# A two-layer sequence kernel on 8 cores: GpSimd adds the two channel slots of the squares of q and k, TensorE sums only over partitions

## The chip, the cores and the metric

One Trainium2 chip, all 8 of its cores. Each core computes four of the 32 output tiles of 128 tokens and no core talks to another. The time is in microseconds of device time of the slowest core. A profile shows the instructions of one execution, here on core 7, whose span (first to last instruction) is 354.8 us. The engines are TensorE (PE, with its weight loads as PEld), VectorE (DVE), ScalarE (ACT), GpSimd (POOL) and SyncE (SP), each with a queue that it works off in order.

## The reference, cut to what matters

Two layers, each with a sequence mixer and an FFN, on x of 2 x 2048 tokens by 256 channels. After each of the four parts a layer norm is taken of x plus what the part returned. The change touches the first mixer:

```python
def _rms(x):
    return x * jax.lax.rsqrt(jnp.mean(x * x, axis=-1, keepdims=True) + EPS)
qkv = _rms(x) @ w_qkv.T
q, k, v = jnp.split(qkv, 3, axis=-1)
q = _rms(q)
k = _rms(k)
w = jnp.exp(k)
kv_cum = jnp.cumsum(w * v, axis=1)
w_cum = jnp.cumsum(w, axis=1)
y = jax.nn.sigmoid(q) * (kv_cum / (w_cum + 1e-06))
uv = y @ w_swiglu.T
u, g = jnp.split(uv, 2, axis=-1)
return x + u * jax.nn.silu(g) @ w_out.T
```

What follows is a low-rank routed FFN (softmax over 6 experts, the top two), a second mixer (projection, a causal convolution of 4 taps, a scan along the tokens, a gate) and a routed FFN of 8 experts with a shared one.

## The kernel before

Each core runs over its whole sequence of 2048 tokens (16 tiles of 128, the first ones zero for cores that own earlier tiles), since both mixers scan along it, and keeps the four tiles it owns for the last parts. Channels lie on the partitions: 256 channels are two slots of 128 (`KD` = 2).

The work is cut into chains, written as Python generators that yield after each step:

- A and B (`chain_a(0)` and `chain_a(1)`): the first mixer. The sequence is cut into 8 pieces of 256 tokens (`AN`); A takes the even ones, B the odd ones, four each.
- L and R (`chain_b(0)`, `chain_b(1)`): the routed FFN of layer 0 and the scan of layer 1, on six units of 2, 2, 4, 4, 2 and 2 tiles; L takes units 0, 2 and 4, R takes 1, 3 and 5. Each unit has two norms.
- H (`chain_h`): the two wide FFNs, one hidden tile after the other.
- T (`chain_t`): the owned tiles of layer 1. W (`chain_w`): loading the weights and splitting each into two f16 parts.

Every engine has one string of letters in `ORDER`, written out by hand or by a planner before the build. `merged` takes the next step of the chain that each letter names, so the string is the order of that engine's queue. `BANKS` gives the PSUM bank of each result in TensorE's order. `AWAKE` names the places where TensorE runs passes over zeros (`keep_awake`, L729) to keep its clock up, 30 of them before the first hidden tile. Waits are on semaphores; a wait at the head of a queue holds everything behind it.

A piece of `chain_a` goes like this. ScalarE squares the tokens (L1077), GpSimd forms the root of their mean (L1691, L1694), VectorE scales (L1451), TensorE turns them (L753), ScalarE and VectorE store the two f16 parts (L1082, L1455). TensorE projects k, q and v into three banks. ScalarE writes the squares of k (L1088) and q (L1093) to `kqv`, a buffer of six slots: k in 0 and 1, v in 2 and 3, q in 4 and 5. TensorE sums them over all channels with a matrix of ones (L815), float32, per piece two matmuls of 256 columns for k and two for q, so that every partition holds the total. ScalarE takes logarithm and exponential (L1101, L1106), VectorE multiplies k and q by the root (L1463), ScalarE takes exponentials (L1111), VectorE forms w v (L1469), scans w and w v over the tokens (L1480, L1482) and multiplies the denominators (L1489). ScalarE inverts by logarithm and exponential (L1117, L1121), GpSimd multiplies (L1699), and y is stored in two f16 parts (L1127 on ScalarE, L1702 on GpSimd).

In chain H each hidden tile goes: TensorE projects g and u, ScalarE takes silu of g (`sg`, L1147), VectorE multiplies by u (L1502), ScalarE writes the high part `hTh` (L1156), GpSimd the low part `hTl` (L1711), TensorE sums both down (L719, L724). `sg` has two places (`SR` = 2) and is given free by L1711. In L and R GpSimd's `root` (L1676, L1679, L1684) forms the reciprocal root of a variance between VectorE's aggregate (L1326) and its scaling (L1332).

Of the kernel before, what the change touches and what calls it, by code (L numbers as in the profile page):

```python
# [22 lines left out]
ALU = mybir.AluOpType  # L23
ACT = mybir.ActivationFunctionType
# [7 lines left out]
P = 128  # L32
# [8 lines left out]
AN = AT * P  # L41
# [6 lines left out]
KD = D // P  # L48
# [69 lines left out]
def selections():  # L118
# [13 lines left out]
    for p in range(P):  # L132
# [6 lines left out]


ORDER = {
    "PE": ("BABAAAAAAAABBBBBBBHHHHHHAHAAAHHAHAAAAHHHHHHHHHHHHHHHHHHHBHHHBHBBBHHHBHBHHHHHHBHHHHLLBLHHHHLHHHAHHHHH"
           "AAAHAAALHHHHLHAHALLHHHHHBHHHHLBBLBBBLLBBBRLRHRHHRHHHRLRHHRHRHHHHLLHHHHHRHHRRHHRHHHRHHHHHHHHHHHHHHHRH"
           "HLLHLRRHHLHHLLHHLHHLLBHHAHHHHAAAAAAAABLBBLBBLBBBRRLRRLHRHHHHRHRHHHHHRRHLHHHHHHHHLLRRHHHRHHHHRRHHHHHH"
           "HHHHHHRHHHHHRHHRLLHLHHHHHHLHHHHHHHHHTTHHHHTTLTLTTTTLLTTTTRRRRLLTTLRLRLHRHRHTHHHHHHHHRTRRHHRHHLHRHHHH"
           "HLHHHHHHHHHHLRHHHHHHHHHHHHRRHHHHHHHHHTHHHTHTTTHTHTTHHTTTTHHHHHHTTHHHHHHHHHHHHHHHHTHHHHHHHTHHHHHHHHHH"
           "HHHHHHHHHHHHHHHHHHHHHHHHHHHHHHHHHHHHH"),
    "ACT": ("BAWBAWWWAAWWAABABWWABWAABWABABHHWHAWHWHWAAHBBAAHBAHHBHHHHHHHBAWWAAHHBHWLHAHBWHHAHLBBHLBHHAWHHWHBHAAH"
           "BLBWWLBBAAHWHLHBWWHAWLBLRABLLLLBBHRLBBALRALHLLLHRLRHLHLHBBHLRHHHHBHLRRRARLALRHHRHRHBRHHHRLRRRHHRRRLH"
           "RRRRLHHLHLHHBHALAAAARAALLBBLLBABRABALLRHLLHRHHRLLLHLHHLHLLHRBLLBLBHHRBRHHRRHLRHRRRHRHHRRRHHRRRLHRRHH"  # L150
           "LHRHRLHHHHHHHTTLTTTTTLTRTTLRRLTTRLLRLLLHLLHHRTHHLTHLLHRLRRHRLRLRLRHRLHHRHRRHRHLLRRLHRHHHRRRRHHHHHTTH"
           "THTTTTTTTHHHTTHHHHHHHTHHHHHTHHHHHHHHHHHHHHHH"),
    "DVE": ("BWAWAWWWBWWAAAAAAAAWBWBWBBAHWAHBBBWBWWHAAHAWHAAHHBHWABAALLWLHLHWLHHWWLLLLABHLBLLBBHBBLALWHLLBLHBLWLW"
           "RRRLLLAABLHWHBLWWRWAWLAARAHLALLABBRLRLRRLRBRLRLRLRRLLRLRRHRBLHBBRRLBLRBHRLRLLHHLLLLLRLLRLRRLLLHRLLRR"
           "LRRHRRHRLLRLHRHRRBALLLLLHLRRLRLRRLLRLLRLRRRRHLRHLLLLLABLLRRRRRLRRAARAAAAALALLLBBRRLRRBRRRRLRRLRHRRLB"
           "LRLLHHLRLRRRRBLHRRLHBBRBLLLLLHLLRHRLRRLRHRRLRRRRHRLHLRLLLHRLRLRRRHRLRLHLLRRLLLLRLHRLLRHRHRLLTTRRRTLT"
           "RTTLRLLTLTTTLRTRRRRTRTRRRRRRRTTRLLLLRRTRTLHTRTHTRLTTTTTTTLTTTLHLLLLLRHRRLRHRRHLRRHRLRRHHLHLRHHLLLHLR"
           "LHHLRLHHLRRRRRRHRHRRLRRRHTTHTTHTTHTTTHHTTTTTTTHTHHHHTTTTTHTTTHTTTTTTTTTHHHHHHHHHHHHHHHHHHTTTT"),
    "POOL": ("BAAAAHHBHBHHBHHHALHHAHAHHHHHBLBBRLHHHRHRHBHAHBHAHLHHABHHHLHHLRAAHRHHRHBHBHHHHLHHHHHHHRTLTTTLTRRHHHHH"
           "HHHHHHHTTTTHTHTHHHHHHHHHHHHHHT"),  # L160
    "SP": "BAWWWWWWWWABWLWBWALLWWWRWLLARRLRBRRLLLLRRRLRRLLRRLLRRTT",
}
BANKS = ("2345673235675423657342326573426573426545245242424572364732462626572356723646456457243653526473562"
         "5625467235764325746237654234746274653723462562573264376474637542736573472637423675432674563267236"
         "4726547265742657342653452643742563742753456732456273562735436754362754375643276345764253674253645"
         "72634572346573246573246573246573")
# [66 lines left out]
KS, VS, QS = slice(0, KD), slice(KD, 2 * KD), slice(2 * KD, 3 * KD)  # L233
# [49 lines left out]
def two_postnorm_layers(nc, x, wpack, small, sel_in, ident_in, out):  # L283
    banks = Banks(BANKS)
    hidden_first, hidden_full = hidden_tiles()

    with ExitStack() as ctx:
        def sb(name, shape, dt=F32):
            return ctx.enter_context(nc.sbuf_tensor(name, shape, dt))
# [4 lines left out]
        def both(name, per):  # L294
            return [Signal(sem, f"{name}{s}", per) for s in range(SETS)]
# [13 lines left out]
        ones = sb("ones", [P, 1])  # L309
# [9 lines left out]
        kqv = sb("kqv", [P, 6, N])  # L319
# [389 lines left out]
        def _(pe):  # L709
# [959 lines left out]
        def _(pool):  # L1669
# [156 lines left out]
```

## Time and profile before

| | |
|---|---|
| runs of the kernel before | 357.44, 378.6 and 391.37 us, median 378.6 |
| profiled execution | 356.89 us |
| its span, by core | 348.8 to 354.8 us |
| TensorE busy | 332.1 us, 94% of the span |
| VectorE busy | 296.7 us, 84% |
| ScalarE busy | 269.6 us, 76% |
| GpSimd busy | 125.0 us, 35%, 160 instructions |
| TensorE's mean granted clock, by core | 0.976 to 0.996 |

The busy share is an average over stages. The 2.1 us between the profiled execution's time and its span lie outside the instructions. The chain that ended last is followed back from the last instruction, at each step to whatever released it; an engine that is busy but not on it could be slower there without moving the end.

### The profile page before, as it was taken

To read this page: it belongs to the slowest core of one execution; us is meant where nothing else is said; L and a number is where in the kernel's file an instruction comes from. 1 tells how busy PE (TensorE), PEld (TensorE's weight loads), DVE (VectorE), ACT (ScalarE), POOL (GpSimd) and SP (SyncE) were. 2 spreads that over 40 slices of the span, in tenths; PEclk is the share of its full clock that TensorE was granted. 3 is DMA by queue.
4 is the path that set the end of the run, shared out by engine and by line. 5 is a ranking of instruction groups with operands and counts; after the bars stand their busy time and mean duration, and the time that the engine had idled before them with its cause. 6 is when DMAs were issued, how large, how long until landed. Compare 5 with 4: busy or idle time off the path is not lost.

```text
span 354.7 us, 7106 instructions; the slowest of 8 cores (348.8 to 354.8 us)
## 1 busy us (share of the span) xinstructions
PE 332.1 (94%) x2512; PEld 236.6 (67%) x2514; DVE 296.7 (84%) x805; ACT 269.6 (76%) x519; POOL 125.0 (35%) x160
## 2 busy tenths in 40 slices
PE   8999999999979999999999997879987999999984
PEld 3767888886756575566877753556955766567971
DVE  4789987788978859978989999985998989697753
ACT  4899979899978987795488868976753998974462
POOL 2014453547112472714422335111362322235334
PEclk9999999999999999999999998996999999999999
DMA  6992045843230040110050013001002010000010
GB/s 146 317 322 85 0 130 143 196 164 108 59 91 0 2 118 3 24 38 0 3 115 5 0 31 90 1 2 30 2 15 47 1 31 0 2 1 2 2 48 15
DMA packets 24955, 21.17 MB, mean 60 GB/s; under 512 B 17832, under 2 KB 23464, under 8 KB 24408
## 3 DMA queue, kind: packets, MB, share of 16 engines
q1 hardware_dynamic: 24920, 20.72, 21.9%
q8 instruction: 20, 0.33, 0.4%
q14 instruction: 15, 0.12, 0.1%
HBM read 15.99 MB, written 0.52 MB: 47 GB/s over the span
## 4 chain that ended last, share of the span: by engine, by line
PE 58%; DVE 20%; ACT 8%; DMA 5%; issue 5%; POOL 3%; SPq 0%; POOLq 0%; DVEq 0%; ACTq 0%
PE bank L719 11%; PE bank L712 10%; PE bank L714 10%; PE bank L713 10%; PE bank L724 7%; DMA xTl<-X 2%; ACT L1054 2%; PE bank L729 2%; PE bank L815 2%; DVE X L1549 2%; DVE tok L1332 2%; DVE bn L1319 2%; DMA pj<-in_wpack_dram 2%; DVE kqv L1482 2%; PE bank L977 2%
## 5 line engine op out<-in xcount | busy, mean ns | idle before, releaser
L1711 POOL TENSOR_TENSOR hTl<-sg,hTh 128x256 f16<-128x256 f32 (+5 forms) x76 | 65.2, 860 | 141.2 <-ACT hTh L1156 140.8
L1054 ACT ACT_TABLE_LOAD x44 | 56.5, 1283 | 0.8
L712 PE MATMUL bank<-yTh,Wh 128*128 128x256 f16 (+1 forms) x180 | 56.7, 315 | 0.3 <-ACT partsT L1163 0.3
L713 PE MATMUL bank<-yTl,Wh 128*128 128x256 f16 (+1 forms) x180 | 56.6, 314 | 0.0
L714 PE MATMUL bank<-yTh,Wl 128*128 128x256 f16 (+1 forms) x180 | 56.5, 314 | 0.0
L1147 ACT ACTIVATE sg<-bank 128x256 f32<-128x256 f32 (+5 forms) x76 | 32.3, 426 | 23.8 <-POOL hTl L1711 13.3
L719 PE MATMUL bank<-Wh,hTh 128*128 128x256 f16 (+1 forms) x184 | 44.8, 275 | 3.1 <-ACT hTh L1156 3.1
L719 PE MATMUL bank<-Wl,hTh 128*128 128x256 f16 (+1 forms) x184 | 44.7, 274 | 0.0
L1549 DVE SCALAR_TENSOR_TENSOR X<-pj,sm,X 128x256 f32<-128x256 f32 (+1 forms) x72 | 42.3, 596 | 2.5 <-ACT X L1217 2.0
L1502 DVE SCALAR_TENSOR_TENSOR sg<-bank,sg 128x256 f32<-128x256 f32 (+5 forms) x76 | 35.6, 472 | 10.2 <-ACT sg L1147 6.9
L1156 ACT ACTIVATE hTh<-sg 128x256 f16<-128x256 f32 (+5 forms) x76 | 34.5, 455 | 6.4 <-DVE sg L1511 3.8
L724 PE MATMUL bank<-Wh,hTl 128*128 128x256 f16 (+1 forms) x184 | 33.3, 277 | 1.3 <-POOL hTl L1711 0.8
L712 PE MATMUL bank<-drive,Wh 128*128 128x384 f16 (+3 forms) x120 | 30.2, 273 | 0.0
L714 PE MATMUL bank<-drive,Wl 128*128 128x384 f16 (+3 forms) x120 | 30.2, 273 | 0.0
L713 PE MATMUL bank<-drive,Wh 128*128 128x384 f16 (+3 forms) x120 | 30.2, 273 | 0.0
L1699 POOL TENSOR_TENSOR kqv<-kqv 128x512 f32<-128x512 f32 x8 | 10.5, 1315 | 42.6 <-ACT kqv L1121 42.6
L719 PEld LDWEIGHTS bank<-Wh,hTh 128*128 128x128 f16 (+1 forms) x184 | 18.0, 98 | 8.9 <-ACT hTh L1156 4.6
L714 PEld LDWEIGHTS bank<-yTh,Wl 128*128 128x128 f16 x180 | 18.0, 100 | 8.8
L712 PEld LDWEIGHTS bank<-yTh,Wh 128*128 128x128 f16 x180 | 18.0, 100 | 8.6 <-issue 0.8
L1594 DVE TENSOR_TENSOR_SCAN drive<-pj,carry,drive 128x256 f32<-128x256 f32 (+1 forms) x24 | 23.0, 960 | 0.4
L724 PEld LDWEIGHTS bank<-Wh,hTl 128*128 128x128 f16 (+1 forms) x184 | 17.4, 99 | 8.9 <-POOL hTl L1711 4.6
L713 PEld LDWEIGHTS bank<-yTl,Wh 128*128 128x128 f16 x180 | 18.1, 100 | 7.6
(206 smaller groups left out, 869.2 us busy)
## 6 DMA issues: line engine op xcount, KB each, us to landing
xa<-in_x_dram SPq DMA_DIRECT2D x8, 256.0 KB, 4.4
mine_y<-in_wpack_dram SPq DMA_DIRECT2D x2, 1024.0 KB, 10.3
pj<-in_wpack_dram SPq DMA_DIRECT2D x1, 1024.0 KB, 8.2
X<-in_wpack_dram SPq DMA_DIRECT2D x1, 1024.0 KB, 10.7
tok<-in_x_dram SPq DMA_DIRECT2D x4, 256.0 KB, 7.0
tok<-in_x_dram SPq DMA_DIRECT2D x2, 512.0 KB, 4.5
drive<-in_wpack_dram SPq DMA_DIRECT2D x1, 1014.0 KB, 13.0
pj<-in_wpack_dram SPq DMA_DIRECT2D x1, 896.0 KB, 10.2
```

The costliest lines, as they stand in the source:

```text
L712: pe.matmul(dst, lhs[0], rhs[0], start=first, stop=False, skip_group_check=True)
L713: pe.matmul(dst, lhs[0], rhs[1], start=False, stop=False, skip_group_check=True)
L714: return pe.matmul(dst, lhs[1], rhs[0], start=False, stop=last, skip_group_check=True)
L719: pe.matmul(dst, lhs, rhs, start=first, stop=False, skip_group_check=True)
L724: return pe.matmul(dst, lhs, rhs, start=False, stop=last, skip_group_check=True)
L1054: act.preload_act_table_set(functions)
L1147: act.activation(place[0:m], g[0:m, 0:cols], ACT.Silu, scale=IWS).then_inc(silu_ok, 1)
L1156: act.activation(hTh[0:m, n % HR, 0:cols], sg_of(which, u, i)[0][0:m], ACT.Copy).then_inc(h_hi, 1)
L1502: dve.scalar_tensor_tensor(out=h, in0=hidden_bank(which, u, i, "u")[0:m, 0:cols], scalar=IWS, in1=h, op0=ALU.mult, op1=ALU.mult).then_inc( ...
L1549: ins = dve.scalar_tensor_tensor(out=v, in0=pj[s][:, j, k:k + n], scalar=smc("conv_w", j * DCONV + k, 1), in1=v, op0=ALU.mult, op1=ALU.add)
L1594: dve.tensor_tensor_scan(f, pj[s][:, j, HIST:HIST + n], f, carry1[:, j:j + 1], ALU.mult, ALU.add).then_inc(scan_ok[s].sem, 1)
L1711: pool.tensor_tensor(hTl[0:m, n % HR, 0:cols], sg_of(which, u, i)[0][0:m], hTh[0:m, n % HR, 0:cols], ALU.subtract).then_inc(h_lo, 1)
```

## The change

TensorE no longer sums the two channel slots. GpSimd adds slot 1 to slot 0 of the squares, in place, once for k and once for q, each 128 partitions by 256 tokens of float32 per slot. A new semaphore, `sq_sum`, tells TensorE, which now runs one matmul for k and one for q per piece. A piece has two more steps in GpSimd's part of `chain_a`, between the root of the tokens' mean and the product that makes y; GpSimd's order has 146 letters in place of 130. The orders of all engines and the banks are written anew, with the same number of letters for the other engines.

An add reads 256 elements on each partition from either slot; the squares, the norm and the product L1699 run over both slots at once, 512 elements.

```diff
 ORDER = {
-    "PE": ("BABAAAAAAAABBBBBBBHHHHHHAHAAAHHAHAAAAHHHHHHHHHHHHHHHHHHHBHHHBHBBBHHHBHBHHHHHHBHHHHLLBLHHHHLHHHAHHHHH"
+    "PE": ("BAAAAAABAAABBBBBBBHHHHHAHAAAAHHHHAAAAHHHHHHHHHHHHHHHHHHHBHHBHHBBBHHHHHHBHHHHHHHHHHLLBLBBLHHHHAHHHHHHH"
...
-    "POOL": ("BAAAAHHBHBHHBHHHALHHAHAHHHHHBLBBRLHHHRHRHBHAHBHAHLHHABHHHLHHLRAAHRHHRHBHBHHHHLHHHHHHHRTLTTTLTRRHHHHH"
-             "HHHHHHHTTTTHTHTHHHHHHHHHHHHHHT"),
...
+    "POOL": ("BAAABBAAAHAHABHBHHBHHHBALHHHBAAHHHHAHABLBBRLHBBHHRHRHBHAHBHAHHLHBHAHHLHHLAARBBAAHRHHRHBHBHHHHLHHHHHH"
+             "HRTLTTTLTRRHHHHHHHHHHHTTHTTHTHTHHHHHHHHHHHHHHT"),
...
         sq_in = both("sq_in", 2)
+        sq_sum = both("sq_sum", 2)
...
-                    dst = claim(("A", h, "sumsq", 0), (sq_in[s].sem, sq_in[s].at(c, 1)))
+                    dst = claim(("A", h, "sumsq", 0), (sq_sum[s].sem, sq_sum[s].at(c, 1)))
                     for q, slots in enumerate((KS, QS)):
                         if q:
-                            pe.wait_ge(sq_in[s].sem, sq_in[s].at(c, q + 1))
-                        for k in range(KD):
-                            mm = pe.matmul(dst[:, q * AN:(q + 1) * AN], ones[:].to_broadcast([P, P]),
-                                           kqv[:, slots.start + k, cols], start=k == 0, stop=k == KD - 1)
+                            pe.wait_ge(sq_sum[s].sem, sq_sum[s].at(c, q + 1))
+                        mm = pe.matmul(dst[:, q * AN:(q + 1) * AN], ones[:].to_broadcast([P, P]),
+                                       kqv[:, slots.start, cols], start=True, stop=True)
                         if q:
                             mm.then_inc(a_full[s].sem, 1)
                         yield
...
+                    for j, slots in enumerate((KS, QS)):
+                        v = kqv[:, slots.start, cols]
+                        pool.wait_ge(sq_in[s].sem, sq_in[s].at(c, j + 1))
+                        pool.tensor_tensor(v, v, kqv[:, slots.start + 1, cols], ALU.add).then_inc(sq_sum[s].sem, 1)
+                        yield
```

## Rows read from the trace of the kernel before

**Rows 1.** The page: busy time of each engine, and the chain by engine.

```profile
PE 332.1 (94%) x2512; PEld 236.6 (67%) x2514; DVE 296.7 (84%) x805; ACT 269.6 (76%) x519; POOL 125.0 (35%) x160
...
PE 58%; DVE 20%; ACT 8%; DMA 5%; issue 5%; POOL 3%; SPq 0%; POOLq 0%; DVEq 0%; ACTq 0%
```

**Rows 2.** Core 7 by stretch: length; busy PE, PEld, DVE, ACT, POOL; clock; DMA.

```profile
90.00:105.00 15.00, 12.97 (x99) 10.13 (x97) 15.00 (x25) 12.44 (x21) 2.40 (x2) 1.00 0.36 82
...
135.00:150.00 15.00, 15.00 (x86) 8.18 (x84) 14.76 (x38) 10.44 (x24) 5.84 (x8) 1.00 0.01 2
...
180.00:195.00 15.00, 15.00 (x100) 10.59 (x100) 14.10 (x39) 12.27 (x21) 3.19 (x3) 1.00 0.28 54
```

**Rows 3.** The chain in order of time, start-up to piece 2: start, us, what.

```profile
19.26 1.89 PE bank L815 x8
...
21.14 7.88 PE bank L729 x30
...
39.78 1.74 PE bank L815 x8
```

**Rows 4.** L815 on TensorE: its group (busy, mean ns), and two blocks by start.

```profile
L815 PE MATMUL bank<-kqv,ones 128*128 128x256 f32 x64 | 15.7, 384 | 0.0
...
62.30 1.04 PE L815 MATMUL bank<-kqv,ones 128*128 128x256 f32 x4
...
99.92 1.96 PE L815 MATMUL bank<-kqv,ones 128*128 128x256 f32 x8
```

**Rows 5.** The chain in order of time, 45 to 106 us.

```profile
51.88 0.60 ACT aTh L1082
...
81.65 0.42 DVE X L1538
...
88.47 0.73 DVE tok L1332 x2
...
100.14 4.96 DMA xTl<-X
```

**Rows 6.** The chain in order of time, unit 3's first norm.

```profile
178.43 0.29 DVE mv L1326 x3
...
178.79 0.83 POOL stat L1676
...
180.79 1.38 DVE tok L1332 x4
```

**Rows 7.** Two-input operations: groups with mean ns; then min/median/max ns by line.

```profile
L1711 POOL TENSOR_TENSOR hTl<-sg,hTh 128x256 f16<-128x256 f32 x32 | 26.2, 820 | 55.1 <-ACT hTh L1156 54.9
...
L1699 POOL TENSOR_TENSOR kqv<-kqv x8: 1272/1274/1455, 24.9 to 216.7; 128x512 f32<-128x512 f32 x8
...
L1489 DVE SCALAR_TENSOR_TENSOR kqv<-kqv x8: 677/682/691, 22.8 to 213.4; 128x512 f32<-128x512 f32 x8
```

**Rows 8.** ScalarE's q squares (L1093) of pieces 1 and 6, by start.

```profile
19.16 0.58 ACT L1093 ACTIVATE kqv<-bank 128x512 f32<-128x512 f32 x1
...
177.63 0.60 ACT L1093 ACTIVATE kqv<-bank 128x512 f32<-128x512 f32 x1 [0.18 <-PE bank L714]
```

**Rows 9.** GpSimd's queue before 89 us: start, us, instruction, idle before it.

```profile
73.35 0.67 POOL L1711 TENSOR_TENSOR hTl<-sg,hTh 128x256 f16<-128x256 f32 x1 [2.41 <-ACT hTh L1156]
...
79.99 1.38 POOL L1711 TENSOR_TENSOR hTl<-sg,hTh 128x256 f16<-128x256 f32 x1 [0.17 <-ACT hTh L1156]
...
88.14 0.20 POOL L1684 TENSOR_TENSOR stat<-stat,sm 128x2 f32<-128x2 f32 x1
```

**Rows 10.** Who waited for whom: us, times, longest.

```profile
POOL hTl L1711 <- ACT hTh L1156: 143.1, 63, 12.1
...
ACT sg L1147 <- POOL hTl L1711: 12.3, 13, 1.4
```

**Rows 11.** Columns of rows 2, 243 to 246 us: core 7, then core 4.

```profile
243.00:246.00 3.00, 3.00 (x11) 1.44 (x10) 2.49 (x5) 1.55 (x3) 0.67 (x1) 0.50 0.01 2
...
243.00:246.00 3.00, 2.88 (x27) 2.32 (x25) 2.92 (x19) 2.97 (x6) 0.68 (x1) 1.00 0.00 0
```

More of the change, by code:

```diff
@@ L141 @@
 ORDER = {
-    "PE": ("BABAAAAAAAABBBBBBBHHHHHHAHAAAHHAHAAAAHHHHHHHHHHHHHHHHHHHBHHHBHBBBHHHBHBHHHHHHBHHHHLLBLHHHHLHHHAHHHHH"
[L143 to L146, printed above, removed]
-           "HHHHHHHHHHHHHHHHHHHHHHHHHHHHHHHHHHHHH"),
@@ L148 @@
[L148 to L158, printed above, removed]
@@ L159 @@
-    "POOL": ("BAAAAHHBHBHHBHHHALHHAHAHHHHHBLBBRLHHHRHRHBHAHBHAHLHHABHHHLHHLRAAHRHHRHBHBHHHHLHHHHHHHRTLTTTLTRRHHHHH"
-           "HHHHHHHTTTTHTHTHHHHHHHHHHHHHHT"),
-    "SP": "BAWWWWWWWWABWLWBWALLWWWRWLLARRLRBRRLLLLRRRLRRLLRRLLRRTT",
-}
[L163 to L166, printed above, removed]
+    "PE": ("BAAAAAABAAABBBBBBBHHHHHAHAAAAHHHHAAAAHHHHHHHHHHHHHHHHHHBHHBHHBBBHHHHHHBHHHHHHHHHHLLBLBBLHHHHAHHHHHHH"
+           "AHAAAAHHHHLALAAHHLLHHHHBHHBHBLLBBBBLBBLHHRRHRHLRHHHHRHRLHHRRHHHHHLLHHHHHHRRHHRRHHHRHHHHHHHHHHHHHRHHH"
+           "HHLLHLRRHLLHHLHLHHHLLAHHBHHHHAAAAAABAABBBBBLLLBBRRRLRLRHHHHHHRRHHHHRHRHLHHHHHHHHLLHRRHRHHHHRRHHHHHHH"
+           "HHHHHHRHHHHHRHRLHLHHHLHHHLHHHHHHHHHTTHHHHHLTTTTLTLLTTTTTTRRRRLLTTLRLRHHLRRHTHHHHHHHHRTRRHHHHHRLHHHHR"
+           "HHLHHHHHHHHHHHLRHHHHHHHHHRRHHHHHHHHHHTHHHTHTHTTTTHTTHHTTTHHHHHHTTHHHHHHHHHHHHHHHHTHHHHHHHTHHHHHHHHHH"
+           "HHHHHHHHHHHHHHHHHHHHHHHHHHHHHHHHHHHHH"),
@@ new lines @@
+    "ACT": ("BAWWAWBWAAWWAABBAWAWBWAABWAABBHHWHAWWAWHHAHBBAAHBAHHBHHHHHHHBAWABAHHWHWLHHBAHHWAHLBLBWBHHHWAHHWHHBAH"
+           "ABBLWLBBAAHWWHLHBWWHALBBRLLLBBHLLRABABRLALHLLHLLRHLRHHLLBHBRLHHHHBHALRLLRRARHRHRRHHHRBHRRRRHLHRHRRHH"
+           "LRRRLHHLRLHHHBALAAAABRBALLLABRLBAALBALLRHLLLRHHRHHLLHHLHLLHBRLLBLBHHRBRHHRRHLRHRRRHRHRHRRHHRRRHLRRHH"
+           "LHHRLRHHHHHHHTTTTTLTLTTRTTLRRLTTRLLRLHLLHHRTLHHTLLLHLHRRLRHRRLRLLHRLHHRRHHRRRHHLRRLLRHHHRRRRHHHHHTTH"
+           "TTTTTTHTTHHHTTHHHHHHHTHHHTHHHHHHHHHHHHHHHHHH"),
@@ new lines @@
+    "DVE": ("WBAWAWBWWWWAAAAAAAAWBWBWBBAHWABBBHWBWWHAHWAAHAAHWHBHABAAWLLLHLHWLHWHWLLLLLALLBLBHBLBLBHWAHBWHBLBLLLW"
+           "RRLRLALBHRLWLABWWWWAHRALAALBBAARHLRLRRLRLRLRLRLRRLRLRLLRBHBBRHLBRRBRHBLLRLRHLHLLRLLRLLLRLLHRLRLLLRRH"
+           "RRLRLRHHRLRLLRRBHRALHLLLRLLLRLRLLRLLRLRRRLRRHRHLLLLRLBALLRRRRRLRRAARAAALAALARLRLBBRLRBRRRRLRRLRRHRLB"
+           "LRLLHHLRLRRRRLHBRRLHBBRBLLLLLHLLRHRLRRLRHRRLRRRHRRLHLRLLLRLRLHRRRRHRLHLRLLLRLLRLLHLRLRHRHRLLTTRRRTTL"
+           "RTTLRLLTLTTTLRTRRRRTRTRRRRRRRTTRLLLLRRTRTLHTRTHRTLTTLTTTTTTTTLHLLLLLHHRRRRHLHRLRRLRLRHHRRRHHHLLLRHLL"
+           "RLLLHHHLRRRHRLRRRHRRRRHHRTTHTTTTHHTTTHHTTTTTTTHTHTTTTTHTHTHTTTTTTTTTTHHHHHHHHHHHHHHHHHHHHTTTT"),
@@ new lines @@
+    "POOL": ("BAAABBAAAHAHABHBHHBHHHBALHHHBAAHHHHAHABLBBRLHBBHHRHRHBHAHBHAHHLHBHAHHLHHLAARBBAAHRHHRHBHBHHHHLHHHHHH"
+           "HRTLTTTLTRRHHHHHHHHHHHTTHTTHTHTHHHHHHHHHHHHHHT"),
+    "SP": "BWAWWWWWWWAWBLWWWALLWARWBWLLRRLRRRBLLLLLRRRRRLLRRLLRRTT",
+}
+BANKS = ("2345673234564723546273236524376524376536756756767624536254365656725674262353537657453236425376432"
+         "5325736542367453267453672454343654372565437437437263526636253467352435637256372654372654367562765"
+         "4275342753274532674536734572367253467425376452374365243652754326754362735674236457345726435726452"
+         "37427276537427653427653427653427")
```

## The prediction

> **What bounds the kernel now.** I read the shares of busy time first [rows 1]: TensorE is busy for 94% of the span, VectorE for 84%, GpSimd for 35%. Read alone, that says that any microsecond taken from TensorE comes off the time. The chain that ended last says less: 58% of it lies on TensorE, 20% on VectorE [rows 1]. The table by stretch [rows 2] shows how they alternate: TensorE is full in 135 to 150 us; in 90 to 105 us VectorE is full (15.00 of 15) and TensorE idles for 2 us; in 180 to 195 us TensorE is full and VectorE nearly (14.10). So for each edit the question is on which engine the chain runs at that moment.
>
> The sums of squares (L815) run eight times, once per piece of 256 tokens, and hold 15.7 us of TensorE [rows 4]. Three of them are on the chain: pieces 0 and 1 at start-up (piece 1 from 19.3 us) and piece 2 from 39.8 us [rows 3]. Piece 3 comes from 62.3 us, piece 5 from 99.9 [rows 4], pieces 6 and 7 behind squares that end after 178 us [rows 8]; none of these is on it. The chain leaves TensorE for ScalarE at 51.9 us, is on VectorE from 81.65 us and ends this stage in the DMA of xTl at 105 us [rows 5]; then it is mostly TensorE, in matmuls with no L815 among them, until about 170 us; around 180 us it goes between VectorE and GpSimd [rows 6].
>
> **What the change takes from TensorE.** Per piece four matmuls become two. The profile records each float32 matmul twice, 64 records for 32 [rows 4]. A block of four (8 records) holds 1.74 us of the chain [rows 3], so one matmul is 0.435 us, a piece saves 0.87 us and the kernel 7.0 us.
>
> **What it adds.** Two GpSimd adds per piece, 16 in all, in place. The squares have 512 elements per partition, but an add takes 256 of them from each slot, so its form is 128x256, float32. Nearest rows: GpSimd's subtraction L1711 at 128x256 takes 0.67 us undisturbed [rows 9] and 0.82 on average [rows 7]; its product L1699 at 128x512 takes 1.27 [rows 7]. An add of float32 to float32 at 256 is not in the trace. Below it lies half of L1699, 0.64 us, above it the stretched mean, 0.82. I take 0.70: 11.2 us over the kernel, on an engine that is busy 125 us [rows 1]. The q sum now waits for both adds, one behind the other, before its one matmul.
>
> A rule on who else pays. VectorE's L1489 reads two SBUF tensors and takes 677 to 691 ns whatever runs beside it, while GpSimd's L1699 goes from 1272 to 1455 [rows 7]. The Trainium skill (GPSIMD Engine Reference, Specifications) has GpSimd share its SBUF interfaces with VectorE, with contention when a VectorE instruction has two SBUF inputs; the trace agrees, and it is GpSimd that stretches. The same page (Engine selection) sends an elementwise add to VectorE, GpSimd being about twice as slow. By that, 16 adds of about 0.35 us (half of L1489) would go to the engine that is full from 90 to 105 us, in place of 0.70 on one that has room: by the page the change puts them on the wrong engine, by rows 2 on the right one.
>
> **Piece by piece, against the profiled execution's 356.9 us** (its span 354.8 and 2.1 around it).
>
> Pieces 0 and 1: piece 1's q squares end at 19.74 us [rows 8], its block ends at 21.14, and there the 30 idle passes start that keep TensorE's clock up [rows 3]. They fill TensorE until 29.0, so all later work hangs on when they begin. After the change the k add is done by then, the q add runs 19.75 to 20.45, its matmul ends near 20.9. The new ScalarE order puts the q squares one step earlier, which can give more. -0.4 us, between 0 and -1.1 (projections done at 19.1 and two matmuls).
>
> Piece 2: its block ends at 41.5 and ScalarE goes on at once, on the chain. Both adds fit ahead of TensorE's arrival at 39.8. -0.9 us, at worst 0.
>
> Pieces 3 and 4: TensorE is nearly full around them but the chain is on ScalarE and then on VectorE. 0.87 each is between nothing and all of it; I take half, -0.9 us, between 0 and -1.7.
>
> GpSimd's queue before 88.3 us [rows 9]: there it works almost without a gap, and the last item, the root of unit 0's second norm, ends at 88.34, just ahead of the VectorE instruction that needs it at 88.47 [rows 5]. The new order puts both adds of piece 4 ahead of it (hTl of tile 14, k add, hTl 15, q add, y of piece 3, then the roots). That is 1.4 us less what gaps it finds. +0.3 us, between 0 and +1.4.
>
> Piece 5: its block runs from 99.92 [rows 4] for 1.96 us; add and matmul after the q squares take less, but the chain is in the DMA of xTl then [rows 5]: 0.
>
> Piece 6: the new GpSimd order is root of unit 2's second norm, k add, q add, root of unit 3's first norm. The q squares run from 177.63 to 178.23 [rows 8], so the q add ends near 179.0. The root of unit 3 started at 178.79, right behind VectorE's aggregate, and VectorE waited for its result until 180.79 [rows 6]. Now it starts at 179.0: +0.2 us, between 0 and +0.7 should the squares come late. Nothing covers it: the new VectorE order keeps aggregate, half and norm together there, and GpSimd's idle time ahead of that root is the time in which the squares are not done either.
>
> Piece 7: its sum is no longer than before, and the chain is VectorE's queue: 0.
>
> The new orders: 132 of TensorE's 537 letters differ, 203 of VectorE's 593. I decoded them into steps. When piece 5's sum is done, TensorE has done 75 steps of the FFN chain in the old order and 73 in the new; at the transposes of pieces 6 and 7, 126 in both. So no step is pulled out of the full stretch behind 105 us; what is won upstream can only shift it. I price the merging itself at 0, between -2 and +2.
>
> Sum: -0.4 - 0.9 - 0.9 + 0.3 + 0.2 = -1.7 us, so 355.2 us. The ends: 356.9 - 3.7 - 2 = 351.2 and 356.9 + 2.1 + 2 = 361.0.
>
> **Rivals.** (a) TensorE is the bound after all. For it: 94% busy, 15.00 of 15 in two stretches [rows 2]. Against it: the chain passes L815 on three pieces only. All six pieces behind the idle passes give 6 x 0.87 = 5.2, with start-up 5.6: 351.3 us; with 2 us from the merging 349.3.
>
> (b) Slower: GpSimd's queue holds the FFN up. Each hidden tile goes from ScalarE to GpSimd (L1711) to TensorE, and ScalarE's next silu waits for it too. An add at the head of that queue holds an hTl behind it for its 0.7 us and for as long as its squares are missing, say one more ScalarE instruction of 0.6. Ten adds of pieces 2 to 6 at 1.3 are 13, less 5.2 saved: +7.8, 364.7 us. For it: ScalarE already waits 12.3 us in 13 waits for hTl [rows 10]. Against it: GpSimd waits 143.1 us in 63 waits for hTh [rows 10], 2.3 us each, more than such an add. It decides where an hTl is ready before the squares ahead of it in the queue.
>
> (c) The clock. In 243 to 246 us core 7 runs at half clock (0.50) with TensorE counted busy all along, core 4 at full clock [rows 11]; their spans are 354.8 and 348.8. The time is that of the slowest core, so a shift of a microsecond in the stretch before can move it with no work changed: towards 350 if no core dips, by about +3 us if start-up dips as well, where TensorE now waits for adds.
>
> **Chances.** The sum 0.56; (a) 0.24; (b) 0.10; (c) 0.10. About 2%, 7.1 us, is what a measurement of this kernel can tell from no change: faster is under 349.8, slower over 364.0. Faster is the far third of (a) and most of (c)'s good half: 0.16. Slower is (b), and 0.04 for a second dip on top of a bad merging: 0.14. Within 2%: 0.70. The likeliest case's own range is 351 to 361; with (a) and (b) 348 to 365. The three runs shown lie at 357.4, 378.6 and 391.4 us, a scatter with the work unchanged; the profiled execution stands at its bottom, 21.7 us under the median, and my number is for an execution like it. The upper end, 377, leaves room for a time taken from among such runs.
>
> **What would show it.** L815 has 32 records and half its busy time. A 128x256 add of kqv stands 16 times at 0.65 to 0.8 us; GpSimd is busy about 136 us. The idle passes start some 0.4 us earlier. Unit 3's first root starts 0.2 to 0.3 us behind its aggregate. The end of the xTl wait (105.1 us) comes 1.5 to 2.5 us earlier, and from there to 170 us nothing changes but the start. I am wrong if it comes 4 us earlier or more and the end moves with it (then (a)), or if ScalarE's waits for hTl grow from 12 to over 20 us (then (b)).

## The result, and the profile after

The changed kernel takes 352.0 us in the median. Its ratio to the kernel before is 0.9849, 95% interval [0.9808, 0.989]; taken again beside other runs of the kernel before it is 0.9892 [0.9841, 0.9943]. The forecast was 355.2 us, a ratio of 0.995. The profiled execution takes 351.51 us, with a span of 349.3 us on core 3. Executions in which a whole die ran for long at a lower clock (397.0 us, one of the four here) are left out of the ratios and of the table below.

The page of the changed kernel, core 3, the lines of [rows 1]:

```profile
PE 324.2 (93%) x2482; PEld 227.0 (65%) x2482; DVE 297.1 (85%) x805; ACT 268.7 (77%) x519; POOL 136.9 (39%) x176
...
DVE 35%; PE 29%; ACT 16%; issue 9%; POOL 6%; DMA 3%; SPq 1%; POOLq 0%; DVEq 0%; ACTq 0%
```

TensorE is busy 7.9 us less, GpSimd 11.9 us more (the two pages are of two cores with different clocks). The chain, 58% on TensorE before, is 29% there now and 35% on VectorE: the chain is one path through one core, and its shares alone say little on which engine is the bound.

The sums and the adds, in the groups by line and in the view of L1700 (duration min/median/max in ns, then whom it waited for and who waited for it), changed kernel, core 3:

```profile
L1700 POOL TENSOR_TENSOR kqv<-kqv 128x256 f32<-128x256 f32 x16 | 13.1, 828 | 26.4 <-ACT kqv L1088 24.7 <-ACT kqv L1093 1.7
...
L815 PE MATMUL bank<-kqv,ones 128*128 128x256 f32 x32 | 8.5, 384 | 0.0
```

```profile
L1700 POOL TENSOR_TENSOR kqv<-kqv x16: 722/732/1282, 15.0 to 181.9; 128x256 f32<-128x256 f32 x16
...
who waited for it (us, times):
  PEld bank L815: 0.3, 1
```

L815 has 32 records and 8.5 us against 15.7 [rows 4]. An add takes 0.73 us in the median, 0.83 on average. TensorE waited for adds 0.3 us in the whole kernel (core 3; 0.8 at most on any core).

Where the 5 us went shows only when one looks at all cores. The view by core, kernel before and then the changed one:

```profile
core 0: 353.3 us, clock 0.983
core 1: 354.4 us, clock 0.983
core 2: 354.7 us, clock 0.979
core 3: 349.3 us, clock 0.992
core 4: 348.8 us, clock 0.996
core 5: 351.9 us, clock 0.988
core 6: 349.9 us, clock 0.988
core 7: 354.8 us, clock 0.976
```

```profile
core 0: 347.8 us, clock 0.996
core 1: 348.8 us, clock 0.995
core 2: 348.3 us, clock 0.992
core 3: 349.3 us, clock 0.991
core 4: 348.7 us, clock 0.992
core 5: 347.9 us, clock 1.000
core 6: 348.1 us, clock 0.999
core 7: 349.1 us, clock 0.995
```

The slowest core gained 5.5 us, but cores with nearly full clock only 0.9 (348.8 on core 4 before, 347.9 on core 5 after). The table by stretch says where the clock fell. The largest loss is at 240 us. It is the kernel before in 240 to 246 us, cores 0, 4 and 7 in this order; the third number from the right is the granted clock:

```profile
240.00:246.00 6.00, 6.00 (x25) 3.79 (x25) 3.72 (x8) 3.55 (x7) 0.67 (x1) 0.52 0.11 22
...
240.00:246.00 6.00, 5.82 (x50) 4.74 (x51) 5.89 (x27) 5.38 (x10) 1.35 (x2) 1.00 0.00 0
...
240.00:246.00 6.00, 5.87 (x21) 2.89 (x22) 4.12 (x8) 3.42 (x6) 1.62 (x2) 0.60 0.21 44
```

Cores 1, 2 and 5 stand at 0.53, 0.55 and 0.60, cores 3 and 6 at 1.00. So five of the eight are near half clock: TensorE is busy nearly all along, with some half as many matmuls as on core 4. The same stretch of the changed kernel, cores 3 and 4, of which core 4 is the worst of all eight:

```profile
240.00:246.00 6.00, 5.67 (x50) 4.48 (x49) 5.89 (x25) 5.37 (x11) 1.68 (x2) 1.00 0.01 3
...
240.00:246.00 6.00, 6.00 (x54) 5.31 (x53) 5.18 (x22) 5.20 (x9) 0.90 (x2) 0.96 0.00 0
```

Cores 2 and 4 do fall in the changed kernel, but earlier and for a shorter time: core 4 stands at 0.52 in 237 to 240 us and at 0.91 in the next three. This is one execution. In the profiled execution of e12, the same kernel again, five of eight cores fall there (0, 1, 3, 5 and 7, at 0.52 to 0.68 in 237 to 240 us), four of them for as short a time and core 1 for twice as long. So what the changed kernel has is mostly shorter dips, not none.

The stretch at 240 us is not all of it. A core's clock loss is its span times one less its mean clock, 8.5 us on core 7 of before, and that stretch holds 3.4 of it. Core 7 of the kernel before also loses 2.9 us in 18 to 36 us and 1.7 in 216 to 222:

```profile
24.00:27.00 3.00, 3.00 (x13) 1.20 (x11) 2.26 (x3) 2.97 (x6) 1.33 (x2) 0.81 0.96 323
...
216.00:219.00 3.00, 2.14 (x9) 0.94 (x8) 2.93 (x5) 2.97 (x6) 1.68 (x2) 0.72 0.52 118
219.00:222.00 3.00, 3.00 (x17) 1.89 (x16) 3.00 (x8) 1.93 (x5) 2.80 (x3) 0.71 0.00 0
```

Core 6 shares the first dip (cores 2 and 3 for about 3 us of it), cores 0 and 2 the second. In the profiled execution of the changed kernel all eight cores stand at 1.00 in 18 to 36 and in 213 to 222 us.

Two theories stood against each other. Theory T: TensorE's time is the bound and the saved matmuls came out nearly in full (rival (a)). Theory C: the work itself gains about what the sum said, and the rest is clock (rival (c)).

### The profile page after: what moved, and what is told of

Its sections match the earlier page's. It is cut to its first block, busy times and chain, and to the rows that moved or that the text cites. A ratio compares the mean times of both kernels' runs of the same rounds, so it can differ in the third digit from the quotient of the medians.

```text
span 349.3 us, 7060 instructions; the slowest of 8 cores (347.8 to 349.3 us)
## 1 busy us (share of the span) xinstructions
PE 324.2 (93%) x2482; PEld 227.0 (65%) x2482; DVE 297.1 (85%) x805; ACT 268.7 (77%) x519; POOL 136.9 (39%) x176
## 4 chain that ended last, share of the span: by engine, by line
DVE 35%; PE 29%; ACT 16%; issue 9%; POOL 6%; DMA 3%; SPq 1%; POOLq 0%; DVEq 0%; ACTq 0%
DVE X L1549 6%; PE bank L720 6%; PE bank L713 5%; PE bank L715 5%; PE bank L714 5%; ACT L1054 4%; PE bank L725 3%; DVE kqv L1482 3%; DVE sg L1502 3%; DMA X<-in_wpack_dram 2%; DVE Wl L1417 2%; DVE drive L1594 2%; DVE bn L1319 2%; DVE kqv L1463 2%; DVE tok L1332 2%
## 5 line engine op out<-in xcount | busy, mean ns | idle before, releaser
L1716 POOL TENSOR_TENSOR hTl<-sg,hTh 128x256 f16<-128x256 f32 (+5 forms) x76 | 63.8, 841 | 122.4 <-ACT hTh L1156 122.0
L713 PE MATMUL bank<-yTh,Wh 128*128 128x256 f16 (+1 forms) x180 | 55.5, 308 | 1.6 <-DVE drive L1588 1.3
L715 PE MATMUL bank<-yTh,Wl 128*128 128x256 f16 (+1 forms) x180 | 55.4, 308 | 0.0
L714 PE MATMUL bank<-yTl,Wh 128*128 128x256 f16 (+1 forms) x180 | 55.4, 308 | 0.0
L1594 DVE TENSOR_TENSOR_SCAN drive<-pj,carry,drive 128x256 f32<-128x256 f32 (+1 forms) x24 | 24.5, 1023 | 0.3
L1700 POOL TENSOR_TENSOR kqv<-kqv 128x256 f32<-128x256 f32 x16 | 13.1, 828 | 26.4 <-ACT kqv L1088 24.7
```

The source lines that it names most:

```text
L713: pe.matmul(dst, lhs[0], rhs[0], start=first, stop=False, skip_group_check=True)
L714: pe.matmul(dst, lhs[0], rhs[1], start=False, stop=False, skip_group_check=True)
L715: return pe.matmul(dst, lhs[1], rhs[0], start=False, stop=last, skip_group_check=True)
L1594: dve.tensor_tensor_scan(f, pj[s][:, j, HIST:HIST + n], f, carry1[:, j:j + 1], ALU.mult, ALU.add).then_inc(scan_ok[s].sem, 1)
L1716: pool.tensor_tensor(hTl[0:m, n % HR, 0:cols], sg_of(which, u, i)[0][0:m], hTh[0:m, n % HR, 0:cols], ALU.subtract).then_inc(h_lo, 1)
```

## The experiments

Each kernel was timed in five rounds beside the kernel before. Every execution that enters a ratio also gives span and mean granted clock for each core. From these the table has two more numbers: the median span of the cores whose clock was 0.996 or more ("full clock"), and the share of cores below 0.988. The last column is the median, over executions, of the slowest core's span.

| kernel | ratio, 95% interval | full clock, us (cores) | below 0.988 | slowest, us |
|---|---|---|---|---|
| before | 1 | 348.8 (179 of 688) | 47% | 354.8 |
| changed (both series) | 0.9849 [0.9808, 0.989], 0.9892 [0.9841, 0.9943] | 347.8 (24 of 64) | 3% | 350.0 |
| e1: new orders, old work | 1.0012 [0.9987, 1.0038] | 351.6 (26 of 96) | 9% | 354.8 |
| e2: old orders, new work | 1.0141 [1.0096, 1.0185] | 353.8 (13 of 32) | 47% | 359.4 |
| e3: changed, matmuls kept | 1.0014 [0.9984, 1.0044] | 351.7 (24 of 80) | 18% | 355.1 |
| e4: before, 8 passes more | 0.995 [0.9924, 0.9976] | 349.3 (41 of 96) | 10% | 352.8 |
| e5: changed, +3.5 us in pieces 0, 1 | 0.9964 [0.9932, 0.9996] | 349.2 (21 of 96) | 27% | 353.1 |
| e6: the same in pieces 3, 4 | 1.0003 [0.9976, 1.003] | 351.2 (43 of 96) | 5% | 354.6 |
| e7: the same in pieces 6, 7 | 0.9979 [0.9947, 1.0011] | 350.6 (37 of 96) | 4% | 353.0 |
| e8: changed, 8 passes more | 0.989 [0.9845, 0.9934] | 348.4 (34 of 48) | 2% | 350.1 |
| e9b: old orders, short sums, no adds | 0.9954 [0.9927, 0.9981] | 347.8 (22 of 88) | 49% | 353.4 |
| e10b: new orders, no adds | 0.9859 [0.982, 0.9897] | 347.7 (11 of 40) | 0% | 350.1 |
| e11: e9b with idle adds that wait | 1.0089 [1.006, 1.0118] | 353.2 (23 of 80) | 33% | 358.2 |
| e13: e9b, 8 passes more | 0.9879 [0.9853, 0.9906] | 348.3 (28 of 48) | 2% | 350.5 |
| e14: e9b with idle adds, no wait | 1.0088 [1.0058, 1.0119] | 352.6 (19 of 64) | 44% | 357.5 |
| e15: e2 with the new GpSimd order | 1.0366 [1.0332, 1.04] | 361.2 (1 of 40) | 75% | 367.7 |

**The change in its parts.** e1 is the kernel before with the new orders and banks (GpSimd's without the letters of the adds).

```diff
-ORDER, BANKS of before
+ORDER, BANKS of the changed kernel, without the 16 letters of the adds
```

> The new orders and banks with the old work: four matmuls per piece, no adds (GpSimd's new order without the 16 letters of the adds). Theory 1 (the gain is the merging, above all that it shifts the idle stretch of TensorE before 240 us, so that the half-clock stretch behind it is shorter or absent): 352 to 353.5 us, ratio 0.985 to 0.99. Theory 2 (the gain is TensorE's 7 us): at or above the kernel before, ratio 0.998 to 1.005. By my sum, in which merging is worth nothing and the matmuls 1.7 us: ratio 1.00.

e2 has the changed code under the old orders; I put the adds into GpSimd's old order myself, each near the place that it has in the new one.

```diff
-ORDER, BANKS of the changed kernel
+ORDER, BANKS of before, with 16 letters for the adds in "POOL"
```

> The change of the work alone: adds on GpSimd and half the matmuls, with the old orders of TensorE, ScalarE, VectorE and SyncE, the old banks, and the adds put into GpSimd's old order each just ahead of where its sum is needed. Theory 1 (merging and clock): ratio 0.995 to 1.005, the half-clock stretch near 240 us still there. Theory 2 (TensorE's work): 351.5 to 353, ratio 0.985 to 0.99. My sum: -1.7 us, ratio 0.995.

e3 is the changed kernel with two matmuls for each sum again, of which the last one counts.

```diff
+for k in (1, 0):
     mm = pe.matmul(dst[:, q * AN:(q + 1) * AN], ones[:].to_broadcast([P, P]),
-                   kqv[:, slots.start, cols], start=True, stop=True)
+                   kqv[:, slots.start + k, cols], start=True, stop=True)
```

> The kernel after with TensorE's work put back: two float32 matmuls per sum again, the first over slot 1 and overwritten by the second, so 7.0 us of TensorE return while adds, waits and orders stay. Theory 1 (clock and merging): within 1.5 us of the kernel after, ratio to before 0.985 to 0.99. Theory 2 (TensorE's work): +5 us, ratio 0.999 to 1.0.

Measured: 1.0012, 1.0141 and 1.0014. New orders alone bring nothing, new work alone costs 1.4%, both together gain 1.1 to 1.5%. In e2 TensorE waits for adds; the view of L1700 of e2, core 5:

```profile
L1700 POOL TENSOR_TENSOR kqv<-kqv x16: 719/830/1566, 13.9 to 189.2; 128x256 f32<-128x256 f32 x16
...
who waited for it (us, times):
  PEld bank L815: 7.0, 11
  PE bank L815: 3.5, 7
```

By e3, 7.0 us put back on TensorE cost 1.65% of 356.9 us against 0.9849, some 5.9 us, which looks like theory T. But the full-clock column says 3.9 (351.7 less 347.8), and 18% of e3's cores fall below 0.988 where 3% of the changed kernel's do. A ratio alone mixes the two.

e1 comes out at 1.0012 for a like reason. On a core at full clock the new orders with the old work are 2.8 us slower than before (351.6 against 348.8), yet the slowest core ends at the same 354.8: a core loses 2.7 us of clock on average in place of 4.2, and 9% of the cores are below 0.988 in place of 47%. So the lesser loss of clock comes with the new orders, and the shorter sums are worth 3.9 us in these orders. The change's 1.0 us at full clock is the sum of both, 2.8 lost and 3.8 won.

**The clock.** e4 puts eight passes over zeros in front of unit 3's first dt, where the kernel before drops to half clock; e8 does so in the changed kernel.

```diff
-         ('B', 3, 'dtp', 0, 0): 1, ('B', 5, 'h112', 0, 0): 2, ('H', 1, 1, 3, 'cw'): 1}
+         ('B', 3, 'dtp', 0, 0): 1, ('B', 3, 'dt', 0, 0): 8, ('B', 5, 'h112', 0, 0): 2, ('H', 1, 1, 3, 'cw'): 1}
```

> The kernel before with one entry more in AWAKE: 8 passes over zeros (1.7 us) ahead of the wait for unit 3's step sizes, where TensorE idled from 238.3 to 240.1 us on core 7. Nothing else is changed. Theory 1 (the clock): the half-clock stretch of 6.8 us near 241 us goes from the cores that had it, 352.5 to 354.5 us, ratio 0.987 to 0.994. Theory 2 (TensorE's work): passes add to TensorE's work and the time stays or grows, ratio 1.0 to 1.005.

> The kernel after with the 8 idle passes ahead of unit 3's step sizes, as in the experiment on the kernel before. The clock theory: the half-clock stretch of 3.4 us that two cores of the kernel after still had near 237 us goes, the slowest core with it: -0.5 to -1.5 us, ratio 0.981 to 0.984. If that stretch costs nothing any more: 0.985, or a little more for the passes.

Measured: 0.995 and 0.989. In e4 the share of cores below 0.988 falls from 47% to 10% and the slowest core gains 2.0 us, although the passes cost a core at full clock 0.5. In the changed kernel they bring nothing: the slowest core ends at 350.1 us against 350.0, a core at full clock 0.6 later.

**Where TensorE's time counts.** In e5, e6 and e7 the changed kernel runs each sum's matmul three times in two of the pieces, 8 matmuls of 0.435 us, 3.5 us more.

```diff
+for _ in range(3 if h in (0, 1) else 1):    # (3, 4) in e6, (6, 7) in e7
     mm = pe.matmul(dst[:, q * AN:(q + 1) * AN], ones[:].to_broadcast([P, P]),
```

> The kernel after with each sum's matmul run three times in place of once for pieces 0 and 1 only (same result): 8 matmuls, 3.5 us of TensorE, all ahead of the 30 idle passes. Fully on the path: +3.5 us over the kernel after, ratio to before 0.995. By my steps (saving at start-up worth 0.4 of the 1.7 us there): a quarter, +0.8 us, ratio 0.987.

> The same for pieces 3 and 4 only, 3.5 us of TensorE between 60 and 85 us, where the chain of before ran on ScalarE and VectorE. TensorE is the bound in spite of that: +3.5 us, ratio 0.995. By my step (half): +1.7 us, ratio 0.990. The chain is right that TensorE is off it: 0, ratio 0.985.

> The same for pieces 6 and 7 only, 3.5 us of TensorE between 177 and 186 us, where the chain ran on VectorE. By my step (nothing): ratio 0.985. TensorE is the bound: +3.5 us, ratio 0.995.

Measured: 0.9964, 1.0003 and 0.9979. Against 0.9849, which was taken on another occasion, that is 4.1, 5.5 and 4.6 us (2.6, 4.0 and 3.1 against 0.9892). At full clock it is 1.4, 3.4 and 2.8 us of the 3.5, and 27% of e5's cores are below 0.988. So time added in pieces 3, 4, 6 and 7 counts nearly in full, also where the chain before ran elsewhere.

**Time taken away in the old orders.** The reverse need not hold. e9b has the old orders and only the shorter sums. e10b is the changed kernel without the adds. Both leave slot 1 out of every sum of squares and so compute something else; so do e11, e13 and e14 below. They serve for their time alone. The edit of e10b, against the changed kernel:

```diff
-pool.tensor_tensor(v, v, kqv[:, slots.start + 1, cols], ALU.add).then_inc(sq_sum[s].sem, 1)
...
-                            pe.wait_ge(sq_sum[s].sem, sq_sum[s].at(c, q + 1))
+                            pe.wait_ge(sq_in[s].sem, sq_in[s].at(c, q + 1))
```

> The orders and banks of before; each sum over the partitions keeps one matmul in place of two, and there are no adds: the matmul reads slot 0 of ScalarE's squares alone, so slot 1 is left out of every sum of squares. Nothing waits for an add and GpSimd's queue is that of before. Theory 1, the adds eat the saving in the old orders (1.009 with adds that TensorE doesn't wait for, 1.014 with those in use), by the time and the waits that they bring to GpSimd's queue: without them 0.982 to 0.988, about 351 us. Theory 2, in the old orders TensorE's time isn't worth anything there, and only orders made for the shorter sums bring it out: 0.995 to 1.005.

> The changed kernel without its 16 adds; the matmul reads slot 0 of ScalarE's squares alone, so slot 1 is left out of every sum of squares. By theory 1 the new orders place the adds where GpSimd idles, so they cost nothing and the ratio is that of the changed kernel, 0.985 to 0.989, within 0.4%. If the 13 us of GpSimd's adds still hold something up in the new orders, it is 0.975 to 0.980.

Measured: 0.9954 and 0.9859. Halving the sums in the old orders gives 1.6 us by the ratio (0.46% of 356.9) and 1.0 us at full clock, out of 7.0. So theory T fails in the old orders; in the new ones the same matmuls are worth 3.9 (e3). Half the cores still fall to low clock (49%), so the shorter sums alone do not mend it. e10b and the changed kernel cannot be told apart: 347.7 and 347.8 us at full clock, so the 16 adds cost nothing in the new orders that these runs resolve.

e12 ran the changed kernel once more; its ratio stands in the table.

> The changed kernel as it is, beside the same runs of the kernel before as the three others, so that the differences to it are taken on one chip: ratio 0.985, 0.981 to 0.989. No theory parts here.

**The decisive one.** e13 is e9b with the eight passes of e4, so it has neither the new orders nor the adds.

> The orders and banks of before, one matmul for each sum, no adds (slot 1 is left out of every sum of squares), and eight passes over zeros ahead of the first dt of unit 3, the place where TensorE's clock fell to half in the kernel before. By the clock theory the shorter sums give 1.0 us on a core at full clock and the passes cost 0.5 there; what falls away is the half clock near 240 us, 2 us or more of the slowest core: ratio 0.985 to 0.990, cores mostly above clock 0.990, spans 348 to 351 us. By the rival that the changed kernel's gain comes from TensorE's time brought out by its orders, it stays at 0.993 to 0.997, like the shorter sums alone (0.9954).

Measured: 0.9879 [0.9853, 0.9906], which overlaps both series of the changed kernel. The view by core of e13:

```profile
core 0: 348.0 us, clock 0.999
...
core 2: 349.7 us, clock 0.991
...
core 4: 348.1 us, clock 1.000
core 5: 350.3 us, clock 0.992
...
core 7: 348.4 us, clock 0.997
```

All eight cores are at clock 1.00 in 240 to 246 us now; the three with the least clock (2, 3 and 5) fall at 213 to 219 us. Against e9b a core at full clock is 0.5 us slower and the slowest core 2.9 us faster, with 2% of the cores below 0.988 in place of 49%. Shorter sums plus a clock that seldom falls at 240 us make the time of the changed kernel, without its orders: theory C holds as the account of the gain over the kernel before. It shows that mending this stretch is enough; that the changed kernel gains by the same stretch alone it does not show, since its profiled execution lacks the two earlier dips as well.

**Why the adds cost 5 us in the old orders.** e11 and e14 are e9b with 16 additions of zeros, 128x256, on GpSimd at e2's places; nobody reads them. In e11 each waits for ScalarE's squares as the real one does, in e14 for nothing. e15 is e2 with GpSimd's order taken from the changed kernel.

```diff
+pool.wait_ge(sq_in[s].sem, sq_in[s].at(c, j + 1))     # e11 only
+pool.tensor_tensor(junk[:], zero[:].to_broadcast([P, AN]), zero[:].to_broadcast([P, AN]), ALU.add)
```

> The orders and banks of before, one matmul for each sum, and 16 adds of 128x256 on GpSimd at the places in its queue that they have in the kernel with the matmuls only; they wait for ScalarE's squares as there, but add zeros into a scratch tile that nobody reads, and TensorE's matmul reads slot 0 of the squares alone, so slot 1 is left out of every sum of squares. Theory: TensorE's own wait for the sum costs the 7 us, not GpSimd's time: ratio 0.980 to 0.990, as without adds. Rival: GpSimd's queue, held by the adds and their waits, holds up what stands behind them (the FFN's sums): 1.005 to 1.015, as with the adds in use.

> As the kernel with idle adds in the old orders (1.0089; slot 1 is left out of every sum of squares), but its 16 idle adds wait for no squares: GpSimd still spends 0.7 to 0.8 us on each at the same places of its queue. If the 27 us in which the queue stood behind an add whose squares weren't there cost the time, this one falls to that without adds: 0.993 to 0.998. If it is GpSimd's 12.8 us themselves, it stays at 1.005 to 1.010.

> Adds in use, one matmul for each sum, everything computed; GpSimd's order is the changed kernel's (it differs from the one that I made in the places of K2, K3, Q3, Q4 and y4 among the FFN's products), the orders of all other engines and the banks are those of before. If the places in GpSimd's queue are what matters: 0.990 to 1.000. If it takes the other engines' orders too, because ScalarE's squares come late for the adds wherever these stand: 1.010 to 1.018, as with my places (1.0141).

Measured: 1.0089, 1.0088 and 1.0366. I had expected e11 at 0.98 to 0.99 and was wrong: TensorE's wait, which e11 hasn't, is worth 0.6 us at full clock (353.8 in e2 less 353.2; 1.9 by the ratios, with real adds that take a little longer), GpSimd's own time 4.8 (352.6 in e14 less 347.8). The waits at the head of the queue cost 0.6 at most (353.2 less 352.6). Only 13 to 23 cores stand behind each of these numbers, so half a microsecond is not resolved; the ratios of e11 and e14 are the same. e14 shows where, in GpSimd's queue ahead of unit 0's second norm, core 1:

```profile
79.98 1.38 POOL L1717 TENSOR_TENSOR hTl<-sg,hTh 128x256 f16<-128x256 f32 x1 [0.17 <-ACT hTh L1157]
81.31 1.30 POOL L1701 TENSOR_TENSOR junk<-zero 128x256 f16<-128x256 f32 x2
82.57 2.10 POOL L1705 TENSOR_TENSOR kqv<-kqv 128x512 f32<-128x512 f32 x1
...
89.67 0.20 POOL L1685 TENSOR_TENSOR stat<-stat,sm 128x2 f32<-128x2 f32 x1
```

and VectorE, the instruction that waits for that result, in the same execution:

```profile
89.90 0.73 DVE L1333 TENSOR_SCALAR tok<-tok,mv,stat 128x256 f32<-128x256 f32 x2 [0.66 <-POOL stat L1685]
```

The same stretch of e9b, core 4, without adds:

```profile
78.21 1.39 POOL L1711 TENSOR_TENSOR hTl<-sg,hTh 128x256 f16<-128x256 f32 x1 [0.15 <-ACT hTh L1156]
79.57 1.26 POOL L1699 TENSOR_TENSOR kqv<-kqv 128x512 f32<-128x512 f32 x1
...
86.36 0.21 POOL L1684 TENSOR_TENSOR stat<-stat,sm 128x2 f32<-128x2 f32 x1
```

From the start of that hTl to the start of the last root 8.2 us become 9.7: two additions, 1.30 us, and a product stretched from 1.26 to 2.10, less what gaps gave back. VectorE goes on at 89.90 in place of 86.70 us; 0.5 of these 3.2 is a later start of this core's idle passes, 1.5 is this stretch of the queue, the rest came from the adds ahead of it.

Core 4 of e14 can be laid beside core 4 of e9b, as their queues run within 0.02 us of each other up to the first idle additions behind 36 us. The delay then grows: 0.5 us at the hTl at 42, 1.2 at the root at 66, 2.9 at unit 0's last root (89.28 against 86.36). There the product keeps its 1.26 us and the two additions ahead of it take 2.13, so the three take 3.4 us on both cores: 1.3 is what undisturbed additions take, and 0.8 is stretch, which falls on one or the other. The changed kernel, core 5, has its adds earlier, one in a gap of the queue:

```profile
78.30 0.77 POOL L1700 TENSOR_TENSOR kqv<-kqv 128x256 f32<-128x256 f32 x1 [1.16 <-ACT kqv L1088]
79.03 0.67 POOL L1716 TENSOR_TENSOR hTl<-sg,hTh 128x256 f16<-128x256 f32 x1
79.66 0.73 POOL L1700 TENSOR_TENSOR kqv<-kqv 128x256 f32<-128x256 f32 x1
80.35 1.27 POOL L1704 TENSOR_TENSOR kqv<-kqv 128x512 f32<-128x512 f32 x1
...
87.35 0.26 POOL L1684 TENSOR_TENSOR stat<-stat,sm 128x2 f32<-128x2 f32 x1
```

Its product is not stretched and its last root ends at 87.6. e15 says that the places alone don't do it: GpSimd's new order beside the old ones of all other engines costs another 2.2% over e2.

## Why the prediction was wrong, by its own steps

The time lies in the forecast range and the change within 2%, but the change is two to three times the sum (1.5%, taken again 1.1%, against 0.5%). Most of it comes from a term that the sum put at nothing.

**The clock, the step that failed.** The sum priced the new orders at 0 because no FFN step is pulled out of the stretch behind 105 us. I looked for work that moves and stopped at 180 us; the largest change in the clock lies at 240 us. There five of eight cores of the kernel before run at half clock for some 7 us; of the changed one two do for some 3. On a core at full clock the change brings 1.0 us (348.8 to 347.8), on the slowest 4.8 in the median (354.8 to 350.0). So some 3.8 us of the gain is clock. Passes ahead of the stretch at 240 us gave the slowest core 2.0 us in e4 and 2.9 in e13; the rest of the 3.8 was not taken apart.

The 0 for the orders also came out right for a wrong reason: with the old work they cost 2.8 us at full clock and give back as much by the clock (e1). And it was added to prices of the sums taken in the old orders, 1.0 us there against 3.9 in the new ones. The two terms cannot be priced apart and added. Rival (c) named this mechanism, the stretch and its direction, and I gave it 0.10, though the spans by core, 348.8 to 354.8 us, had said beforehand that what parts the cores is larger than the sum.

**The work.** The sum of -1.7 us stands against -1.0 measured at full clock, for the change (24 cores) and for the shorter sums alone (e9b). Its terms:

Start-up, -0.4: right on five cores, wrong in sign on three. The first idle pass starts at 21.0 to 22.2 us in the kernel before, at 21.4 on average over the cores. In the changed kernel it starts at 20.7 to 21.3 on cores 0, 2, 4, 5 and 6, 0.4 earlier on average, and at 22.5 to 23.0 on cores 1, 3 and 7. Cores 5 and 3:

```profile
21.32 6.72 PE L730 MATMUL bank<-zero 128*128 128x512 f16 x30
```

```profile
23.03 6.72 PE L730 MATMUL bank<-zero 128*128 128x512 f16 x30
```

Core 3 runs at a clock of 0.50 in 12 to 15 us, as cores 1 and 7 do for part of it; no core of the kernel before falls there. That was the "start-up dips as well" of rival (c), at a smaller price: core 3 ends 1.4 us behind core 5. The 30 passes take 6.72 us here. The 7.9 us of the prediction, to 29.0, were read on core 7 at a clock of 0.81, which was a first sign that the core read was a disturbed one.

Piece 2 and pieces 3 and 4, -0.9 each, and pieces 6 and 7 at 0: no run takes them away one by one. e9b gives 1.0 us for all eight pieces, less than the three terms; e6 and e7 give 3.4 and 2.8 us where 3.5 are added. In the old orders time taken from TensorE returns a seventh; in the new ones time added costs 1.4 to 3.4 of 3.5, and 3.9 of 7.0 over all pieces. Half a price for pieces 3 and 4 was too low for the new orders and, by the little that all eight pieces give, rather high for the old.

GpSimd's queue, +0.3 with an upper end of 1.4: in the new orders 0 (e10b). In the old orders the adds' time costs 4.8 us, over three times my upper end. I had priced the two adds of one piece by their own duration; in e14 that stretch of the queue costs 1.5, and adds of earlier pieces, which I held for free, had put it back already.

Piece 6, +0.2: as predicted. The root of unit 3 starts at 176.73, behind the q add. GpSimd's queue, changed kernel, core 3:

```profile
175.36 1.41 POOL L1700 TENSOR_TENSOR kqv<-kqv 128x256 f32<-128x256 f32 x2 [3.16 <-ACT kqv L1088]
176.73 0.92 POOL L1676 TENSOR_TENSOR stat<-mv,eps 128x4 f32<-128x4 f32 x1
```

The add, 0.70 us: 0.73 in the median and 0.83 on average, 13.1 us in all in place of 11.2, within the bounds of 0.64 and 0.82 but for the mean's last hundredth. At most it takes 1.28, on core 3 for instance 1.24 at 40.07 us, while VectorE runs L1489. By the Trainium skill (GPSIMD Engine Reference, Engine selection) such an add belongs on VectorE; here it costs nothing that shows on GpSimd in the new orders (e10b) and 4.8 us at other places of its queue (e14), so the places decide more than the engine's speed. That VectorE would have been worse was not tried.

The wait for xTl, forecast 1.5 to 2.5 us earlier, is gone. The matmul that ended it at 105.14 on core 7 [rows 5] starts without a wait, on core 5 of the changed kernel:

```profile
100.19 0.38 PE L725 MATMUL bank<-xTl,Wh 128*118 128x256 f16 x2
```

On the full-clock core 4 of before it stood at 102.78: 2.6 us earlier there, of which 1.0 reaches the end. On core 7, the one of the forecast, it starts at 101.37, 3.8 us earlier and close to the 4 us that I had named as the sign of rival (a). The prediction also had nothing change behind 105 us but the start. Over half of this lead is lost again before the end, and where was not followed.

**The rivals.** (a) gave 351.3 us, near the 351.5 of the profiled execution, for another reason: removal in the old orders is worth 1.0 us, not 5.6. A number that fits is no evidence for its mechanism. (b) is wrong for the changed kernel, where ScalarE's waits for hTl went from 12.3 [rows 10] to 10.9 us. In the old orders the slower side is real (e2, e11, e14), yet through the roots of a norm and not through hTl.

**The chances.** 0.56 for a sum without the clock was too much. Every part of its range rested on the slowest core of one execution, which was one of the disturbed ones; a forecast had to say whether the stretches of low clock stay.

**What stays open.** Why the clock falls at 240 us on some cores and not on others is not settled: core 7 had TensorE busy for 8.52 of the 12 us from 228 to 240, but core 0 with 9.84 fell as well and core 4 with 9.64 did not. That the new orders make low clock rarer is shown by e1 (9% of its cores below 0.988 against 47%); which of the moved letters does it wasn't tried.

## What to carry to other kernels

Look at every core's span and clock before anything else: where the time is that of the slowest of eight and the cores differ by more than the change is worth, price the work on the undisturbed cores and the clock as a term of its own. A queue order written for one set of durations can answer badly to any other: here the same 7.0 us of TensorE were worth 1.0 in the old orders and 3.9 in the new. So a change of code must be tried with the orders made for it and without. An instruction in a full queue costs what it puts back behind it, and that adds up from one to the next.

## What the runs showed of the hardware

Over all kernels of the table a core's span follows its clock: a fit with one level for each kernel and one slope gives 0.80 us of span for each microsecond of clock lost, with 0.83 us (root mean square) left over. The kernel before loses 4.2 us of clock per core on average, the changed one 1.8.

The granted clock is not always full or half over a stretch: cores 6 and 7 of the kernel before stand at 0.81 in each 3 us from 21 to 33 us, with TensorE busy throughout; the cause was not looked for.

An addition of zeros into f16 on GpSimd takes 0.66 us in the median and up to 1.44 (e11, core 5); the float32 add in use takes 0.73, and up to 1.57 (e2). The product of 128x512 is stretched from 1.26 to 2.10 us in one place on six of eight cores (e14). VectorE's L1489 with the same two-input form stays at 679 to 691 ns in the changed kernel (core 3), as in [rows 7].
